# Another order for the first loads of a two-layer decoder kernel

## The edit

SyncE now issues x, two of the gates' loads (`dg_w`, `dg_dt`), the q and k columns of the first weights (1 MB, a semaphore of their own), the convolution weights of round 0 and then the v columns (1 MB). ScalarE issues the identity, `dg_upper` and `dg_alog`. It is now ScalarE that waits for x and the identity. The constants (masks, swap, norm weight) move from the head of `delta_rounds` to `layer_norm`, ahead of the z weights, and VectorE waits for them only where it first reads them. The projections of q and k in round 0 wait for their half of the weights alone. No arithmetic changes; the logits still wait for all four loads of the gates.

```diff
 def start(nc, m, x, ident4, fetch, fetch_small):
             sp.dma_start(m.x[:], x.rearrange("(c p) d -> p c d", p=P)).then_inc(s_load, 16)
             fetch(sp)
-            sp.wait_ge(s_load, 32)
...
             act.dma_start(m.ident[:], ident4.rearrange("p (n q) -> p n q", n=4)).then_inc(s_load, 16)
             fetch_small(act)
+            act.wait_ge(s_load, 32)
...
-    def fetch(self, sp):
+    def fetch_logits(self, sp):
         s_in, d = self.s["in"], self.d
         sp.dma_start(self.w[:], d["dn_wba"]).then_inc(s_in, 16)
         sp.dma_start(self.dt[:], d["dn_dt"].partition_broadcast(P)).then_inc(s_in, 16)
-        sp.dma_start(self.alog[:], d["dn_alog"].partition_broadcast(P)).then_inc(s_in, 16)
-        sp.dma_start(self.upper[:], d["dn_upper"]).then_inc(s_in, 16)
+
+    def fetch_sums(self, act):
+        s_in, d = self.s["in"], self.d
+        act.dma_start(self.upper[:], d["dn_upper"]).then_inc(s_in, 16)
+        act.dma_start(self.alog[:], d["dn_alog"].partition_broadcast(P)).then_inc(s_in, 16)
...
-        start(nc, m, d["x"], d["ident4"], lambda sp: sp.dma_start(w, d["dn_w"][0]).then_inc(s_w, 16),
-              first_gates.fetch)
+        def fetch_weights(sp):
+            first_gates.fetch_logits(sp)
+            sp.dma_start(w[:, :, :, 0:2 * HW], d["dn_w"][0, :, :, :, 0:2 * HW]).then_inc(s_wqk, 16)
+            sp.dma_start(cw[0][:], d["dn_cw"][0]).then_inc(s_cw[0], 16)
+            sp.dma_start(w[:, :, :, 2 * HW:QKV], d["dn_w"][0, :, :, :, 2 * HW:QKV]).then_inc(s_w, 16)
+        start(nc, m, d["x"], d["ident4"], fetch_weights, first_gates.fetch_sums)
 
         def fetch(sp):
+            for dst, src in ((masks, "masks"), (swap, "swap"), (nw, "nw")):
+                sp.dma_start(dst[:], d["dn_" + src]).then_inc(s_cst, 16)
             sp.dma_start(wz, d["dn_wz"][0]).then_inc(s_wz, 16)
...
-                for dst, src in ((masks, "masks"), (nw, "nw"), (swap, "swap")):
-                    sp.dma_start(dst[:], d["dn_" + src]).then_inc(s_cst, 16)
-
                 for e in range(ROUNDS):
                     s = e % 2
-                    sp.wait_ge(vj.sem, vj.after(e - 2, LAST_CONV))
-                    sp.dma_start(cw[s][:], d["dn_cw"][e]).then_inc(s_cw[s], 16)
+                    if not first(e):
+                        sp.wait_ge(vj.sem, vj.after(e - 2, LAST_CONV))
+                        sp.dma_start(cw[s][:], d["dn_cw"][e]).then_inc(s_cw[s], 16)
...
                 def project(e, jobs):
-                    pe.wait_ge(s_w, e * 16 + 16)
+                    if not first(e):
+                        pe.wait_ge(s_w, e * 16 + 16)
                     for n, job in ((PJ.index(p), p) for p in jobs):
                         bank = take(job, e, e - 1)
                         if first(e):
+                            pe.wait_ge(s_wqk if job[1] < 2 else s_w, 16)
...
-                dve.wait_ge(s_cst, 48)
                 dve.wait_ge(s_pad, 1)
                 first_gates.vector(dve)
...
                 def front(e, s):
+                    if first(e):
+                        dve.wait_ge(s_cst, 48)
```

More of the change, by code:

```diff
@@ L303, in delta_attention @@
     s_w, s_wz = m.sem("dn_w"), m.sem("dn_wz")
+    s_wqk, s_cst, s_cw = m.sem("dn_w_qk"), m.sem("dn_cst"), [m.sem(f"dn_cw{s}") for s in range(2)]
     with ExitStack() as tmp:
@@ L306, in sb @@
             return tmp.enter_context(nc.sbuf_tensor(f"dn_{name}", shape, F32))
+        nw, masks, swap = sb("nw", [HW, 1]), sb("masks", [P, 7, P // 2]), sb("swap", [P, P])
+        cw = [sb(f"cw{s}", [P, J, 2 + GR, TAPS]) for s in range(2)]
         gates = sb("gates", [P, ROUNDS, 2, NT, GR])
@@ L310, in delta_attention, with delta_rounds @@
         first_gates = DeltaGates(nc, m, tmp, d, gates)
-        start(nc, m, d["x"], d["ident4"], lambda sp: sp.dma_start(w, d["dn_w"][0]).then_inc(s_w, 16),
-              first_gates.fetch)
+        def fetch_weights(sp):
[4 more added lines that the diff above has]
+        start(nc, m, d["x"], d["ident4"], fetch_weights, first_gates.fetch_sums)
         def fetch(sp):
+            for dst, src in ((masks, "masks"), (swap, "swap"), (nw, "nw")):
+                sp.dma_start(dst[:], d["dn_" + src]).then_inc(s_cst, 16)
             sp.dma_start(wz, d["dn_wz"][0]).then_inc(s_wz, 16)
         layer_norm(nc, m, norm, range(C), fetch)
-        delta_rounds(nc, m, d, gates, first_gates, w, wz, s_w, s_wz, pool, fold)
-def delta_rounds(nc, m, d, gates, first_gates, w, wz, s_w, s_wz, pool, fold):
+        delta_rounds(nc, m, d, gates, first_gates, w, wz, cw, (nw, masks, swap), s_w, s_wqk, s_wz, s_cw, s_cst, pool, fold)
+def delta_rounds(nc, m, d, gates, first_gates, w, wz, cw, constants, s_w, s_wqk, s_wz, s_cw, s_cst, pool, fold):
     GS = [(h, c) for h in range(GR) for c in range(C)]
@@ L399, in delta_rounds @@
     s_rows = m.sem("dn_rows_loaded")
-    s_cst, s_pad = (m.sem(f"dn_{n}") for n in ("cst", "pad"))
-    s_cw, s_wo = [m.sem(f"dn_cw{s}") for s in range(2)], m.sem("dn_wo")
+    s_pad, s_wo = m.sem("dn_pad"), m.sem("dn_wo")
+    nw, masks, swap = constants
     LAST_CONV = V_PROJ[-1]
@@ L456, in sb @@
             return tmp.enter_context(nc.sbuf_tensor(f"dn_{name}", shape, F32))
-        cw = [sb(f"cw{s}", [P, J, NCH, TAPS]) for s in range(2)]
         wo = sb("wo", [HW, J, GR, D])
-        nw = sb("nw", [HW, 1])
         ones = sb("ones", [P, 32])
@@ L462, in delta_rounds @@
         ones3 = tmp.enter_context(nc.sbuf_tensor("dn_ones3", [3, P], BF16))
-        masks = sb("masks", [P, TOP + 1, P // 2])
-        swap = sb("swap", [P, P])
         w0 = sb("w0", [P, C, PR * 2, P // 4])
```

## The computation

```python
h = layernorm(x)                                   # x is 4 x 256 x 256
q, k, v, z = split(h @ W_qkvz)                     # 16 key heads, 32 value heads of 128
q, k, v = silu(causal_conv(q, k, v, conv_w))       # 4 taps
beta = sigmoid(h @ W_b)                            # the gates
g = -exp(A_log) * softplus(h @ W_a + dt_bias)
o = chunk_gated_delta_rule(l2norm(q), l2norm(k), v, g, beta)   # chunks; cumsum of g
y = (rmsnorm(o) * norm_weight * silu(z)) @ W_out
```

## The kernel as it stood

| | before |
|---|---|
| time, median of 3 runs | 813.86 us (811.38 to 816.05) |
| the profiled execution | 810.08 us, span of its slowest core 808.2 us |
| TensorE busy | 685.3 us, 85% of the span |
| VectorE busy | 440.8 us, 55% |
| ScalarE busy | 324.3 us, 40% |
| read from HBM | 53.35 MB, 66 GB/s over the span |
| spans of the cores | 795.5 to 808.2 us |

### Profiler output for the unedited kernel

The page is one execution under the profiler, slowest core; times in us unless marked ns, Lnnn a source line. Parts: engine busy times, 40 slices in busy tenths (PEclk is TensorE's granted clock), DMA queues, the critical chain, the costliest instruction groups (busy, mean ns, idle before and its releaser), DMA issues. The chain is left out here.

```text
span 808.2 us, 16363 instructions; the slowest of 8 cores (795.5 to 808.2 us)
## 1 busy us (share of the span) xinstructions
PE 685.3 (85%) x6708; PEld 525.3 (65%) x6708; DVE 440.8 (55%) x886; ACT 324.3 (40%) x731; POOL 176.0 (22%) x160
## 2 busy tenths in 40 slices
PE   0978889988988898999968799999994975767998
PEld 0857777777877786888856455566562863545666
DVE  0596878686886788333523666666641134362111
ACT  1853643255315641233214566666640103352211
POOL 1030008200640055000420333333320000331111
PEclk9979999999999999577989899999997986778999
DMA  7060020202020203121029200000003950000800
GB/s 206 13 199 2 15 94 1 108 3 107 1 107 2 95 23 122 47 94 48 1 69 326 62 1 1 1 1 1 2 0 118 327 203 1 1 1 0 277 17 6
DMA packets 11177, 54.58 MB, mean 68 GB/s; under 512 B 2592, under 2 KB 4256, under 8 KB 6880
## 3 DMA queue, kind: packets, MB, share of 16 engines
q1 hardware_dynamic: 10384, 53.11, 20.2%
q10 hardware_dynamic: 720, 0.43, 0.2%
HBM read 53.35 MB, written 0.13 MB: 66 GB/s over the span
## 5 line engine op out<-in xcount | busy, mean ns | idle before, releaser
L1540 POOL TENSOR_SCALAR mla_prob<-mla_prob,mla_rec 128x1601 f32<-128x1601 f32 x32 | 51.3, 1603 | 129.5 <-DVE mla_rec L1604 129.5
L663 PE MATMUL bank<-xnT,pool 128*128 128x256 f32 x256 | 65.1, 411 | 1.8 <-DVE dn_AT L1143 1.8
L1583 DVE TENSOR_REDUCE mla_nh<-bank 128x1 f32<-128x800 f32 x64 | 60.6, 987 | 10.9 <-PE bank L1479 10.6
L1071 POOL TENSOR_TENSOR dn_R<-dn_vp,dn_ks 128x512 f32<-128x512 f32 x8 | 10.0, 1270 | 248.5 <-DVE dn_ks L1226 248.5
L1479 PE MATMUL bank<-mla_rot,mla_q 64*128 64x400 f32 (+1 forms) x256 | 56.8, 550 | 4.3 <-ACT mla_prob L1556 2.8
L663 PEld LDWEIGHTS bank<-xnT,pool 128*128 128x128 f32 x256 | 51.1, 205 | 11.2 <-issue 2.9
L1507 PE MATMUL bank<-pool,mla_kv 128*64 128x256 f32 (+1 forms) x416 | 51.3, 386 | 2.4 <-ACT mla_cT L1571 2.4
L1556 ACT ACTIVATE mla_prob<-bank,mla_nm 128x800 f32<-128x800 f32 x32 | 29.7, 929 | 55.3 <-DVE mla_nm L1586 55.3
L916 ACT ACTIVATE pool<-bank 128x512 f32<-128x512 f32 x32 | 18.6, 592 | 80.9 <-PE bank L663 60.7
L1494 PE MATMUL bank<-ident,mla_prob 128*128 128x128 f32 x384 | 48.7, 277 | 0.4 <-DVE pool L1594 0.4
L1507 PEld LDWEIGHTS bank<-pool,mla_kv 128*64 128x64 f32 (+1 forms) x416 | 28.5, 136 | 28.5 <-issue 12.0
(11 more groups left out here) (300 smaller groups left out, 1440.1 us busy)
## 6 DMA issues: line engine op xcount, KB each, us to landing
pool<-in_m_w SPq DMA_DIRECT2D x12, 1152.0 KB, 9.1
pool<-in_dn_w SPq DMA_DIRECT2D x4, 2048.0 KB, 9.6
pool<-in_mla_tall SPq DMA_DIRECT2D x8, 704.0 KB, 4.9
moe_ring<-in_m_w SPq DMA_DIRECT2D x4, 1152.0 KB, 31.7
pool<-in_dn_wz SPq DMA_DIRECT2D x4, 1024.0 KB, 9.7
dn_wo<-in_dn_wo SPq DMA_DIRECT2D x4, 1024.0 KB, 5.6
pool<-in_mla_low SPq DMA_DIRECT2D x8, 192.0 KB, 3.6
ffn_gate<-in_f_gate SPq DMA_DIRECT2D x1, 1024.0 KB, 8.5
```

What stands on the lines that cost most here:

```text
L663: last = nc.tensor.matmul(m.bank[:, bank, SEQ * a:SEQ * a + SEQ], w[:, k, 2 * hf + a, HW * ch:HW * ch + HW], m.xnT[:, k, :], start=(k == 0 ...
L1540: nc.gpsimd.tensor_scalar(prob[:, u % 2, :], prob[:, u % 2, :], rec[:, u % 2:u % 2 + 1], 1.0, ALU.mult, ALU.mult).then_inc(s_pn, 1)
L1583: nc.vector.tensor_reduce(nh[:, u % 2, half:half + 1], m.bank[:, 2 * half:2 * half + 2, 0:width], mybir.AxisListType.XY, ALU.max, negate=T ...
```

## A guess before measuring

The prediction took the start to be bound by the `dg_upper` load: gate matmuls 10.3 us earlier, with 0.5 us allowed for a late gate load, make about 10 us less, 804 us, range 800 to 809 us.

## Measured

New time over old: 0.9919, so faster.

The changed kernel takes 809.6 us (median of 19 runs, 803.72 to 835.9) beside 814.84 us before (19 runs on the same chips). The ratio is 0.9919, with a 95% interval of 0.9892 to 0.9946: of 814.84 us that is 6.6 us less, between 4.4 and 8.8. The profiled execution took 810.61 us with a slowest core of 808.5 us, hardly less than before; a single slowest core scatters too much to show 6 us (the spans of the changed kernel's cores run from 787.5 to 808.5 us).

A forecast was written before the change was run, and what follows sets the result against it.

The forecast's parts named there:

- The wait that was named: Before the first gate matmul at 20.04 us, TensorE waits 11.41 us for the 64 KB load `dg_upper`.
- the smaller loss: On TensorE: its earlier start is paid back by a lower granted clock later; no size or separate chance given.
- gate matmuls start at about 9.7 instead of 20.0 us, which takes off 10.3 us: At the first gate matmuls: loads sent earlier remove 10.3 us of waiting, and everything behind shifts whole.
- by 9 to 10 us: First weights: about 1.7 MB up to the q and k half's end takes near 8 us at 219 GB/s.
- The named way to no gain: First loads: 1 KB runs halve the rate or gate loads interleave; gates start near 19 us, about 814 us; within 0.5%: 0.10.

## Afterwards

### Why the prediction was right on the side and too large in size

**The wait that was named was the right one, and it is the main cause of the gain.** The forecast said that the kernel starts late because the first gate matmul waits 11.41 us for a 64 KB load, `dg_upper`, and that all behind it would shift whole. The load landed 3.6 us after its issue (core 7) instead of 17.3 (core 3). On the mean of the eight cores the gate matmuls start at 14.31 us instead of 19.51 and the convolution at 27.35 instead of 32.59, 5.2 us earlier; 13.1 us lie between the two both before and after, so the convolution's whole gain comes from the first wait. The kernel became 6.6 us faster (4.4 to 8.8), which agrees with 5.2.

**Nothing was given back later.** The forecast feared a lower TensorE clock as the smaller loss. Over the undisturbed runs the mean granted clock of all cores was 0.918 after and 0.917 before, and the mean of the cores' spans fell by 6.7 us, from 803.1 (27 runs taken beside the experiments) to 796.4 us (16 runs). So the start's shift reaches the end.

**The failed step was the size: "gate matmuls start at about 9.7 instead of 20.0 us, which takes off 10.3 us".** They start at 14.31 us instead of 19.51 on the mean, 5.2 us earlier. The first two points below make the whole difference (10.3 less 2.0 less 3.15 is 5.15); the third was the next limit behind them and cost the changed kernel nothing yet.

- *The row was that of one core.* Core 3 had written its input early (8.24 us); on the mean of the cores that row starts at 9.51 us, on cores 1, 2, 4 and 6 at 10.3 to 11.0. With the block free at its end, the gate matmuls start 1.73 us after it: the kernel with the constants issued later had them at 11.16 us. Only 19.51 - (9.51 + 1.73) = 8.3 us were to be had there, 2.0 less than forecast.
- *SyncE held the block.* The forecast counted nothing for issuing. With 2 MB in 1 KB runs queued, the issue of the masks took 5.39 us on core 7 (0.33 us there with the weights in one load), and all engines meet SyncE at the end of the layer norm. With constants and z weights issued one block later, the gate matmuls came 3.15 us earlier and the convolution 1.65 us.
- *The weights came late, which would have been the next wait.* The forecast had the q and k half in "by 9 to 10 us", at the old rate of 219 GB/s. It landed at 13.9 us on core 7, as from 5 to 8 us only 22 GB/s moved. With the hold by SyncE gone the projections did wait for it, which is why the 3.15 us became 1.65 at the convolution. The standstill came in all four kernels that issued a broadcast load (`dg_dt` or `dg_alog`, one 128-byte row copied to 128 partitions) before the weights, and in none of the four that issued the weights before both; with both behind the half, 193 GB/s moved in that stretch and the half landed at 10.7 to 12.1 us. Moving `dg_dt` alone changed nothing. With SyncE's hold left in place the earlier weights gained nothing in time (807.99 us). Why such a load holds back what is issued after it is open.

With the hold and the standstill both mended, and the logits waiting for their own weights alone, the convolution starts at 24.72 us, 7.9 us before the old start, and the kernel gains 8.3 us (5.5 to 11.1): most of the 10 us of the forecast.

**Why the wait went was only half understood.** The forecast gave it to the order of the loads. With the four gate loads put back in their old order the convolution started at 26.86 us, as early as in the change: cutting the weights into 1 KB runs was enough for this gain, as `dg_upper` then landed at 13.9 us instead of 20.0. With the weights whole and the new order kept it started at 27.44 us: the order was enough too, by the start and by the mean of the cores' spans (5.0 us less than before), though the time of the slowest core does not show it (ratio 0.9973, 0.992 to 1.0026). That the two together did no better is due to SyncE's hold, which ends at about the same time: with the new order, the small pieces and the hold gone the gate matmuls start at 11.16 us, before the old order has its loads in. In the kernel before, the two queues moved 13 packets each in one microsecond, 0.01 MB beside 0.21 MB, one small piece for each large one.

**The named way to no gain did not come.** It was that 1 KB runs halve the rate or that the small loads still interleave with the weights. Between 8 and 12 us, when only pieces under 2 KB were under way, the changed kernel moved 240 GB/s on core 7; with the whole rows the kernel before moved 245 from 5 to 12 us on core 3. The last small load was in at 8.94 us. The range of 800 to 809 us is just passed by the median of all 19 runs, 809.6 us; by the ratio, 813.86 us before becomes 807.3.

### What to carry to other kernels

When a small load blocks the start, look at the packets of the other queue beside it: moving it ahead helps, and so does cutting the large load into smaller pieces. Do not add the two gains up before looking for the wait that stands next. Then check what the cut costs the issuing engine, and keep long issues out of a block whose end others wait for. Read the first microseconds on all cores, since the slowest core of one profile is not the typical one at the start.

### What the runs showed of the hardware that was not expected

- Two 16 KB loads that copy one 128-byte row to 128 partitions seem to cost more than their bytes. In the four kernels that issued them, or one of them on the other queue, before the weights, the transfer engines were nearly idle from 5 to 8 us (31 to 52 GB/s on the mean of the cores); in the four that issued both after, they were not (151 to 237 GB/s). The cause is open.
- The issue of one load took 0.33 us on seven of eight cores behind 2 MB in 16 KB rows, and 1.7 to 6.0 us in the four kernels where about 2,000 pieces of 1 KB (also 2 MB) stood ahead of it in the same stage.
- Loads in 1 KB runs kept the rate: 240 GB/s from 8 to 12 us on core 7, all in pieces under 2 KB, beside 245 from 5 to 12 us with the weights in 16 KB rows (core 3, before the change).
